# A graph network on one core: four-head softmax done as two pairs, four weight subtractions on GpSimd, and a residual added by TensorE

## The chip, the core and the metric

One core of a Trainium2 chip. It has five engines with a queue of instructions each: TensorE (PE in the rows; PEld is its weight load), VectorE (DVE), ScalarE (ACT), GpSimd (POOL) and SyncE (SP, which here only issues transfers). Each queue runs in order; queues wait for each other through semaphores. On-chip data lie in SBUF, products land in the eight banks of PSUM. The metric is the time of one execution on the device, in microseconds (us).

## What is computed

Four graph blocks run one after the other over 128 nodes of 768 features; each ends in a residual sum and a layer norm. The change touches the last block only (the "deep block"). Cut to that block:

```python
def gat_conv(x, W, a_src, a_dst, bias, heads, out_ch, concat):
    xl = (x @ W).reshape(n, heads, out_ch)
    e = leaky_relu(alpha_src[src] + alpha_dst[dst], 0.2)   # alpha_* = sum(xl * a_*, -1), per head
    e = exp(e - segment_max(e, dst)[dst])
    alpha = e / (segment_sum(e, dst)[dst] + 1e-16)
    out = segment_sum(xl[src] * alpha[:, :, None], dst)    # + bias
h = relu(layer_norm(gat_conv(x, W1, ..., heads=4, out_ch=256), g1, be1))
h1 = h + (x @ Wr1 + br1)                                   # 128 x 1024
h = layer_norm(gat_conv(h1, W2, ..., heads=1, out_ch=768), g2, be2)
x = layernorm(x + h + (h1 @ Wr2 + br2))
```

## The kernel before

The edges become a dense 128x128 matrix of counts, so a softmax over edges is a masked softmax over 128 columns for each head (`e4`), and an aggregation is a product with the transposed weights (`alphaT4`). Nothing is scheduled by a planner: the order on each engine is the order in which its block of the code is written.

**Weights.** All matrices stream in as units of 128x1536 numbers into a ring (`load`, `follow`, on SP). Products that need high precision use a unit as two parts: ScalarE rounds it to its high part (`late_high`, a cast), a subtraction writes the low part (`late_low`, 128x1536, on VectorE), and TensorE adds three products, high by high, high by low and low by high (`late_products`, passes "high" and "low"). The deep block's matrices are W1 = `U_G1` (units 54 to 57), Wr1 = `U_R1` (used whole, in 4-byte products), W2 = `U_G2` (62 to 65) and Wr2 = `U_R2` (66 to 69). In `U_G2` and `U_R2` the first two units hold the columns of half 0, the other two those of half 1.

**The deep block, first half ("g1").** TensorE: transposes of x, product with W1 (halves of 512 columns, two heads each; `g1_proj`), then `residual` (x @ Wr1, eight chunks c of six products, banks A[2] and A[3], `r1_proj` after chunks 3 and 7) with the logits, the transposes of alpha and the aggregation set in between, then eight transposes of the normalised rows. ScalarE copies a half of the projection out (`copy_h`, `conv_h`), copies logits (`raw_logits`), takes exponentials, copies alphaT, and casts units 62 to 65 in between. VectorE weighs each half with the attention vectors (`terms_of`), writes the diagonals for the logits, takes leaky ReLU, maximum, sums and quotients for all four heads at once (`attention`), has the subtractions of units 62 to 65 in between and behind, and then takes the statistics of the aggregated rows (`bn_stats`), normalises them, and adds the residual (`deep_sum`, L1520; each of eight sums reads PSUM, a column and one SBUF tensor).

**Second half ("g2").** TensorE: W2 in "high" over both halves, "low" over both, then `second_residual` for half 0, the logits, rows of biases, `second_residual` for half 1 in parts, the aggregation (`g2_agg`). VectorE: low parts of the activations (L1533), units 66 and 67, the weighing, the softmax with units 68 and 69 in between, statistics, and two layer norms. It adds Wr2's product to x itself (`add_residual`, L1545), once before the statistics and once in the last norm.

**GpSimd** builds a few constants early on, and then only raises a variance to the power -0.5 for each layer norm (`reciprocal_deviation(n)`, L379, nine of them). SP loads units 63 to 66 behind `g1_proj`, in order.

Of the kernel before, what the change touches and what calls it, by code (L numbers as in the profile page):

```python
# [13 lines left out]
P = 128  # L14
# [6 lines left out]
HC = 3  # L21
# [33 lines left out]

LATE = [*range(U_V, U_V + 3), *range(U_WO, U_WO + 3), *range(U_G1, U_R1), *range(U_G2, U_END)]

# [42 lines left out]
CONV = {"c1": 0, "c2": 1, "g1": 2, "g2": 3}  # L100
# [6 lines left out]
def gnn_kernel(nc, x_in, src_in, dst_in, edge_in, stream_in, cols_in, rows_in, blk_in, blka_in, att_in, out):  # L107
    ctx = ExitStack()
    with ctx:
# [249 lines left out]
        def _(pool):  # L359
# [34 lines left out]
            for n in range(LAYERS + 6):  # L394
                reciprocal_deviation(n)
# [3 lines left out]
        def _(pe):  # L399
# [49 lines left out]
            def late_products(u0, bank_, parts_, chunks, half, w, passes=("high", "low"), ready=None, ks=None,  # L449
# [4 lines left out]
                for which in passes:  # L454
                    for k in ks:
# [5 lines left out]
                        if which == "high":  # L461
                            if (b % UNIT == 0 or k == ks[0]) and u in LATE:
                                pe.wait_ge(sem("late_low"), LATE.index(u) + 1)
# [337 lines left out]
            for c in range(KC):  # L801
                if c % HC == 0:
                    pe.wait_ge(sem("conv_h"), 2 * CONV["c1"] + c // HC + 1)
# [7 lines left out]
            for half in range(2):  # L811
                pe.wait_ge(sem("conv_h"), 2 * CONV["c2"] + half + 1)
# [3 lines left out]

            x_transposes(2)
            for half in range(2):
                late_products(U_G1, A[half], (act_high, act_low), KC, half, 512, stop=True, ready=None if half else (
                    lambda which, k: pe.wait_ge(sem("act_" + which), 2 * LAYERS + 3 + k // HC)  # L820
                    if k % HC == 0 else None)).then_inc(sem("g1_proj"), 1)
            pe.wait_ge(sem("actT"), 10)
# [14 lines left out]

            residual(range(2))
# [4 lines left out]
            pe.wait_ge(sem("conv_alphaT"), CONV["g1"] + 1)  # L843
            for half in range(2):
                pe.wait_ge(sem("conv_h"), 2 * CONV["g1"] + half + 1)
                for h in (2 * half, 2 * half + 1):
                    mm = pe.matmul(T[half][:, (h % 2) * O3:(h % 2 + 1) * O3], alphaT4[:, h, :],
                                   h_nat[:, h * O3:(h + 1) * O3], start=False, stop=True, skip_group_check=True)
                mm.then_inc(sem("g1_agg"), 1)
            residual([6, 7])  # L850
            for c in range(K3):
# [35 lines left out]
            for i in range(2):  # L887
                pe.wait_ge(sem("conv_h"), 2 * CONV["g2"] + i + 1)
# [6 lines left out]
        def _(act):  # L895
# [138 lines left out]
            def copy_h(banks, w, half, name):  # L1034
                act.wait_ge(sem(name + "_proj"), half + 1)
# [43 lines left out]
            copy_actT(2 * LAYERS + 8)  # L1079
            copy_h(A[0:2], 512, 0, "g1")  # L1080
# [27 lines left out]
        def _(v):  # L1108
# [362 lines left out]
            def terms_of(heads, name, w):  # L1471
# [3 lines left out]
                for half in range(2):  # L1475
                    v.wait_ge(sem("conv_h"), 2 * CONV[name] + half + 1)
# [153 lines left out]
```

## Time and profile before

| | |
|---|---|
| median of three runs | 269.21 us (266.90, 269.21, 272.17) |
| the profiled execution, its own time | 266.95 us |
| its span, first to last instruction | 265.2 us |
| the deep block in it, from the first product with W1 | 207.4 to 265.2 us |
| mean granted clock of TensorE | 0.983 of full speed |

A profile is one execution. Its time is 1.75 us more than the span, which lies around the instructions. Busy shares are averages over all four blocks; the change is read from the last 58 us, where rows give start and length of single instructions. TensorE's records overlap their neighbours, so its pace is read from the distance between starts. A 4-byte (f32) product is recorded as two matmuls, a transpose or a product of high and low parts as one.

### The profile page before, as it was taken

The numbers are of one execution on the slowest core, as the hardware profiler recorded it, in microseconds if no ns is written. First come the engines' busy times: TensorE is split into PE (matmuls) and PEld (weight loads), VectorE is DVE, ScalarE is ACT, GpSimd is POOL, SyncE is SP. The second block draws the span as 40 slices with busy tenths as digits, with TensorE's granted clock in tenths as the row PEclk, the third lists the DMA queues.
The fourth block names the chain that finished last, engine by engine and source line by source line (L and its number), as shares of the span: only waits on it lengthen the run. The fifth ranks groups of instructions, "written<-read, shape, count | busy, mean of one in ns | idle before, by whom it ended". The sixth has DMA issues, their size and how long they took to land.

```text
span 265.2 us, 3812 instructions
## 1 busy us (share of the span) xinstructions
PE 243.3 (92%) x1328; PEld 190.7 (72%) x1339; DVE 211.8 (80%) x449; ACT 122.2 (46%) x174; POOL 16.3 (6%) x32
## 2 busy tenths in 40 slices
PE   8998999999999999999987999899999999779980
PEld 4586887689868986795875959466654788669850
DVE  0977898789968996999998987977654258889965
ACT  3263594829472956325564015751421337267100
POOL 4005600000000000000000000000000000000000
PEclk9999999999999999999999999999999999979995
DMA  7999989953995498999739480044251029000001
GB/s 262 418 338 373 418 322 342 355 202 155 353 358 188 171 352 355 402 422 410 317 126 422 167 331 28 0 190 146 79 202 79 0 100 377 0 2 0 0 1 59
DMA packets 12571, 58.50 MB, mean 221 GB/s; under 512 B 2630, under 2 KB 3078, under 8 KB 12422
## 3 DMA queue, kind: packets, MB, share of 16 engines
q1 hardware_dynamic: 12556, 58.30, 57.2%
q8 instruction: 9, 0.15, 0.2%
q14 instruction: 6, 0.05, 0.0%
HBM read 57.82 MB, written 0.47 MB: 220 GB/s over the span
## 4 chain that ended last, share of the span: by engine, by line
PE 46%; DVE 31%; issue 7%; ACT 5%; DMA 5%; SPq 2%; POOL 2%; DVEq 1%; POOLq 0%; ACTq 0%
PE bank L430 6%; DVE lows L1143 5%; PE bank L602 5%; PE bank L595 5%; DVE nodes L1308 4%; PE bank L597 4%; PE bank L467 4%; DMA blka<-in_blka 4%; PE bank L469 4%; PE bank L471 3%; DVE highs L1341 3%; POOL rstd L379 2%; PE bank L412 2%; DVE norm L1204 1%; DMA region<-in_rows 1%
## 5 line engine op out<-in xcount | busy, mean ns | idle before, releaser
L1143 DVE TENSOR_TENSOR lows<-ring,highs 128x1536 fp32r<-128x1536 f32 x30 | 51.7, 1757 | 0.7 <-ACT highs L908 0.3
L908 ACT CAST highs<-ring 128x1536 fp32r<-128x1536 f32 x30 | 42.6, 1485 | 8.4 <-DMA ring<-in_stream 8.4
L595 PE MATMUL bank<-highs,act_parts 128*128 128x384 f32 x108 | 38.1, 353 | 2.1 <-ACT act_parts L954 0.8
L597 PE MATMUL bank<-lows,act_parts 128*128 128x384 f32 x108 | 36.3, 336 | 0.0
L403 PE MATMUL bank<-warm 128*128 128x512 bf16 x106 | 28.0, 401 | 2.3 <-POOL warm L360 1.3
L430 PE MATMUL bank<-ring,actT 128*128 128x384 f32 x72 | 24.7, 494 | 0.0
L595 PEld LDWEIGHTS bank<-highs,act_parts 128*128 128x128 f32 x108 | 20.3, 188 | 5.6 <-issue 2.1
L973 ACT CAST lows<-ring 128x1536 fp32r<-128x1536 f32 x14 | 20.3, 1485 | 7.5 <-PE bank L471 5.1
L467 PE MATMUL bank<-lows,act_parts 128*128 128x384 f32 x56 | 20.6, 368 | 0.1
L602 PE MATMUL bank<-highs,act_parts 128*128 128x384 f32 x108 | 20.7, 336 | 0.0
L597 PEld LDWEIGHTS bank<-lows,act_parts 128*128 128x128 f32 x108 | 20.3, 188 | 0.0
L430 PEld LDWEIGHTS bank<-ring,actT 128*128 128x128 f32 x72 | 13.6, 194 | 9.1 <-issue 1.0
L403 PEld LDWEIGHTS bank<-warm 128*128 128x128 bf16 x115 | 10.9, 102 | 12.8 <-issue 2.5
L602 PEld LDWEIGHTS bank<-highs,act_parts 128*128 128x128 f32 x108 | 18.8, 188 | 0.1
L379 POOL TENSOR_TENSOR rstd<-veps,mhalf 128x1 f32<-128x1 f32 x9 | 4.9, 550 | 225.6 <-DVE veps L1196 157.9
L1341 DVE TENSOR_TENSOR highs<-ring,lows 128x1536 fp32r<-128x1536 f32 x10 | 17.3, 1752 | 1.1 <-ACT lows L973 1.1
L469 PE MATMUL bank<-lows,act_parts 128*128 128x384 f32 (+1 forms) x40 | 14.8, 371 | 0.0
L469 PE MATMUL bank<-highs,act_parts 128*128 128x384 f32 x40 | 13.6, 341 | 0.0
L1036 ACT COPY h_nat<-bank 128x384 f32<-128x384 f32 (+1 forms) x8 | 4.0, 506 | 19.7 <-PE bank L430 10.5
L1308 DVE CUSTOM_DVE_ANT_0 nodes<-ring,pair 128x384 f32<-128x384 f32 x24 | 11.9, 554 | 0.1
L467 PEld LDWEIGHTS bank<-lows,act_parts 128*128 128x128 f32 x56 | 11.2, 201 | 0.9 <-issue 0.3
L1308 DVE CUSTOM_DVE_ANT_0 nodes<-ring,att_c 128x384 f32<-128x384 f32 x24 | 11.8, 552 | 0.0
(228 smaller groups left out, 434.9 us busy)
## 6 DMA issues: line engine op xcount, KB each, us to landing
ring<-in_stream SPq DMA_DIRECT2D x65, 768.0 KB, 6.7
ring<-in_edge SPq DMA_DIRECT2D x2, 768.0 KB, 8.5
region<-in_att SPq DMA_DIRECT2D x1, 1024.0 KB, 4.2
att_c<-in_att SPq DMA_DIRECT2D x1, 768.0 KB, 15.6
pair<-in_att SPq DMA_DIRECT2D x1, 768.0 KB, 8.7
region<-in_att SPq DMA_DIRECT2D x1, 768.0 KB, 6.2
ring<-in_edge SPq DMA_DIRECT2D x1, 640.0 KB, 10.3
x<-in_x SPq DMA_DIRECT2D x1, 384.0 KB, 3.1
```

Of the source, the lines that this page charges most:

```text
L403: pe.matmul(bank_[:, :], warm[:, 0:P], warm[:, :], start=True, stop=True)
L430: mm = pe.matmul(bank_[:, 0:w], lhsT[:, k, :], ring[:, o:o + w], start=(k == 0), stop=(stop and k == chunks - 1))
L467: pe.matmul(bank_[:, 0:w], high[:, k, :], rounded(wh, w), start=(k == 0 and not after_rows), stop=False)
L469: mm = pe.matmul(bank_[:, 0:w], high[:, k, :], rounded(wl, w), start=False, stop=False)
L595: pe.matmul(bank_[:, 0:HALF], high, highs_r[:, b:b + HALF], start=(k == 0), stop=False)
L597: pe.matmul(bank_[:, 0:HALF], high, lows_r[:, b:b + HALF], start=False, stop=False)
L602: pe.matmul(bank_[:, 0:HALF], low, highs_r[:, b:b + HALF], start=False, stop=False)
L908: act.copy(highs_r[:, u], ring[:, u]).then_inc(sem("weight_high"), 1)
L973: act.copy(rounded(high_place(u), UNIT), ring[:, place(u):place(u) + UNIT]).then_inc(sem("late_high"), 1)
L1143: v.tensor_tensor(lows_r[:, u], ring[:, u], highs_r[:, u].bitcast(F32), ALU.subtract).then_inc(sem("weight_low"), 1)
L1308: v.tensor_tensor_reduce(junk_of_two(), ring[:, at:at + HALF], att[name][:, i * D + half * HALF:i * D + (half + 1) * HALF], 1.0, 0.0, ALU. ...
L1341: v.tensor_tensor(rounded(place(u), UNIT), ring[:, place(u):place(u) + UNIT], rounded(high_place(u), UNIT).bitcast(F32), ALU.subtract).the ...
```

## The change

In the first half of the deep block the four heads are handled as two pairs. Each pair has its own logits, copy, maximum, exponentials, sums, transposes and aggregation, on all engines, and the first pair starts between the two passes of the projection of the second half. VectorE keeps units 62, 63, 66 and 67; units 64, 65, 68 and 69 (`POOL_LOWS`) are subtracted by GpSimd, in its queue behind the power for g1's norm and ahead of the last two. Unit 63 is subtracted between the two `bn_stats`. The residual chunks are spread anew, with chunk 7 behind the transposes of the normalised rows. In the second half x is added by TensorE (identity times x, into A[2] and A[3]), and VectorE's last step reads that sum from PSUM.

```diff
+POOL_LOWS = [U_G2 + 2, U_G2 + 3, U_R2 + 2, U_R2 + 3]
...
@@ gpsimd
-            for n in range(LAYERS + 6):
+            for n in range(LAYERS + 4):
+                reciprocal_deviation(n)
+            for u in POOL_LOWS:
+                pool.wait_ge(sem("late_high"), LATE.index(u) + 1)
+                pool.tensor_tensor(rounded(place(u), UNIT), ring[:, place(u):place(u) + UNIT],
+                                   rounded(high_place(u), UNIT).bitcast(F32), ALU.subtract
+                                   ).then_inc(sem("pool_low"), 1)
+            for n in range(LAYERS + 4, LAYERS + 6):
                 reciprocal_deviation(n)
@@ tensor
+            def pair_logits(p):
+
+                pe.matmul(G[0][:, 0:2 * P], identb[:, :], mask2[:, 0:2, :].rearrange("p h n -> p (h n)"),
+                          start=True, stop=False)
+                pe.wait_ge(sem("conv_diag"), CONV["g1"] + p + 1)
+                pe.matmul(G[0][:, 0:2 * P], onesf[:, :], diag4[:, 2 * p:2 * p + 2, :].rearrange("p h n -> p (h n)"),
+                          start=False, stop=True).then_inc(sem("conv_logits"), 1)
...
+            late_products(U_G1, A[1], (act_high, act_low), KC, 1, 512, ["high"])
+            pair_logits(0)
+            late_products(U_G1, A[1], (act_high, act_low), KC, 1, 512, ["low"], stop=True).then_inc(sem("g1_proj"), 1)
+            pe.wait_ge(sem("actT"), 10)
             residual(range(2))
-            logits(G[0], H3, "g1")
-            residual(range(2, 6))
+            pe.wait_ge(sem("conv_raw"), CONV["g1"] + 1)
+            pair_logits(1)
             first_rows(T, "g1b", 0, 512, stop=True)
-            alpha_transposes(G[1], H3, "g1")
...
-            residual([6, 7])
+            residual([2])
+            pair_transposes(0)
+            residual([3])
+            pair_aggregate(0)
+            pair_transposes(1)
+            residual([4])
+            pair_aggregate(1)
+            residual([5, 6])
             for c in range(K3):
...
+            residual([7])
...
-                return add_row(A[2 + half], "ln2b", half * HALF, HALF, stop=half == 0)
+                add_row(A[2 + half], "ln2b", half * HALF, HALF, stop=False)
+                return pe.matmul(A[2 + half][:, 0:HALF], ident[:, :], x[:, half * HALF:(half + 1) * HALF],
+                                 start=False, stop=half == 0)
@@ scalar
             copy_h(A[0:2], 512, 0, "g1")
+            pair_raw(0)
             copy_h(A[0:2], 512, 1, "g1")
-
+            pair_exponentials(0)
             late_high(U_G2)
-            raw_logits(H3, "g1")
+            pair_raw(1)
+            copy_pair_alphaT(0)
+            pair_exponentials(1)
             late_high(U_G2 + 1)
-            exponentials(H3, "g1")
+            copy_pair_alphaT(1)
             late_high(U_G2 + 2)
-            copy_alphaT(H3, "g1")
             late_high(U_G2 + 3)
@@ vector
-            terms_of(H3, "g1", 512)
-            attention(H3, "g1", True, in_logits=(U_G2,), in_exponentials=(U_G2 + 1,))
-            for u in range(U_G2 + 2, U_R2):
-                late_low(u)
...
+            terms_of(H3, "g1", 512, [0])
+            pair_diagonals(0)
+            pair_maximum(0)
+            terms_of(H3, "g1", 512, [1])
+            pair_diagonals(1)
+            pair_alpha(0)
+            pair_maximum(1)
+            late_low(U_G2)
+            pair_alpha(1)
             for half in range(2):
                 v.wait_ge(sem("g1_agg"), half + 1)
                 step(v.bn_stats(stats[:, 6 * half:6 * half + 6], T[half][:, :]))
+                if half == 0:
+                    late_low(U_G2 + 1)
...
-            attention(1, "g2", True, in_logits=(U_R2 + 2,), in_exponentials=(U_R2 + 3,))
-
-            def add_residual(half):
-                v.wait_ge(sem("r2_proj"), half + 1)
-                s = slice(half * HALF, (half + 1) * HALF)
-                step(v.tensor_tensor(x[:, s], A[2 + half][:, 0:HALF], x[:, s], ALU.add))
-
-            add_residual(0)
+            attention(1, "g2", True)
...
-                if half == 1:
-                    add_residual(1)
-                step(v.scalar_tensor_tensor(x[:, s], norm[:, s], rstd[:, 0:1], x[:, s], ALU.mult, ALU.add))
+                v.wait_ge(sem("r2_proj"), half + 1)
+                step(v.scalar_tensor_tensor(x[:, s], norm[:, s], rstd[:, 0:1], A[2 + half][:, 0:HALF],
+                                            ALU.mult, ALU.add))
```

`pair_raw`, `pair_exponentials`, `copy_pair_alphaT`, `pair_diagonals`, `pair_maximum` and `pair_alpha` are the old steps, written for two heads.

The order on TensorE before, from the low pass of the projection's second half (bank1) to the residual behind the aggregation (bank2 and bank3 take the residual, bank6 logits, bank7 transposes, bank4 and bank5 the aggregation):

```order
L471 MATMUL bank1<-highs,act_parts 128x512 x6
L832 MATMUL bank2<-actT,ring 128x128 x12
L772 MATMUL bank6<-mask2,identb 128x512
L778 MATMUL bank6<-region,onesf 128x512
L832 MATMUL bank2<-actT,ring 128x128 x12
L832 MATMUL bank3<-actT,ring 128x128 x12
L412 MATMUL bank4<-row3,ones3 128x512
L412 MATMUL bank5<-row3,ones3 128x512
L785 MATMUL bank7<-ident,region 128x128 x4
L847 MATMUL bank4<-h_nat,region 128x256 x2
L847 MATMUL bank5<-h_nat,region 128x256 x2
L832 MATMUL bank3<-actT,ring 128x128 x12
```

The same place of the change, up to the aggregation of the first pair:

```order
L849 MATMUL bank6<-mask2,identb 128x256
L852 MATMUL bank6<-region,onesf 128x256
L487 MATMUL bank1<-highs,act_parts 128x512 x6
L841 MATMUL bank2<-actT,ring 128x128 x12
L849 MATMUL bank6<-mask2,identb 128x256
L852 MATMUL bank6<-region,onesf 128x256
L428 MATMUL bank4<-row3,ones3 128x512
L428 MATMUL bank5<-row3,ones3 128x512
L841 MATMUL bank2<-actT,ring 128x128 x6
L859 MATMUL bank7<-ident,region 128x128 x2
L841 MATMUL bank2<-actT,ring 128x128 x6
L867 MATMUL bank4<-h_nat,region 128x256 x2
```

Logits of two heads now stand ahead of the low pass, those of the other two behind two residual chunks, and the first aggregation has four residual chunks ahead of it instead of six.

VectorE before, from the quotients of the softmax to g1's norm (the two subtractions of L1341 are units 64 and 65):

```order
L1468 TENSOR_SCALAR region<-region,small 128x128 x4
L1341 TENSOR_TENSOR highs<-ring,lows 128x1536 x2
L1514 BN_STATS stats<-bank4 128x6
L1514 BN_STATS stats<-bank5 128x6
L1195 BN_AGGR mv<-stats 128x2
L1196 TENSOR_SCALAR veps<-mv 128x1
```

The same place of the change (the one subtraction is unit 63):

```order
L1603 TENSOR_SCALAR region<-region,small 128x128 x2
L1617 BN_STATS stats<-bank4 128x6
L1408 TENSOR_TENSOR highs<-ring,lows 128x1536
L1617 BN_STATS stats<-bank5 128x6
L1262 BN_AGGR mv<-stats 128x2
L1263 TENSOR_SCALAR veps<-mv 128x1
```

Units 64 and 65 have left the queue here, and 63 has moved in between the statistics.

GpSimd's whole queue in the change behind its early constants (L388 is the power; the seventh is g1's):

```order
L391 MEMSET region 128x1536
L392 MEMSET region 128x1536
L399 COPY region<-wlr 64x6x128 x4
L388 TENSOR_TENSOR rstd<-veps,mhalf 128x1 x7
L407 TENSOR_TENSOR highs<-ring,lows 128x1536 x4
L388 TENSOR_TENSOR rstd<-veps,mhalf 128x1 x2
```

Before, the nine powers stood there in one run; now the four subtractions stand between the seventh and the eighth.

## Rows read from the trace of the kernel before

**Rows 1.** The page's first part: busy time, share of the span, instructions

```profile
PE 243.3 (92%) x1328; PEld 190.7 (72%) x1339; DVE 211.8 (80%) x449; ACT 122.2 (46%) x174; POOL 16.3 (6%) x32
```

**Rows 2.** The chain that ended last, 190 to 266: start, length, what

```profile
228.98 0.71 DVE highs L1341
...
230.65 0.70 DVE stats L1514
...
233.17 0.82 DVE norm L1204
...
235.49 0.57 PE bank L467
...
248.49 0.28 PE bank L778 x2
...
253.88 0.66 PE bank L889 x2
```

**Rows 3.** Timeline of TensorE in the first half: start, length, instructions

```profile
215.54 2.84 PE L832 MATMUL bank<-actT,ring 128*128 128x128 f32 x24
218.61 1.13 PE L778 MATMUL bank<-region,onesf 128*128 128x512 f32 x2 [0.23 <-DVE region L1444]
...
225.03 0.60 PE L412 MATMUL bank<-row,ones 3*128 3x512 bf16 x2
226.29 0.66 PE L785 MATMUL bank<-ident,region 128*128 128x128 f32 x4 [0.67 <-DVE region L1468]
227.63 1.99 PE L847 MATMUL bank<-h_nat,region 128*128 128x256 f32 x8 [0.68 <-ACT region L1057]
...
234.04 1.37 PE L854 MATMUL bank<-ident,norm 128*128 128x128 f32 x8 [1.74 <-DVE norm L1204]
```

**Rows 4.** Timelines of VectorE and ScalarE, 205 to 266

```profile
216.36 0.43 DVE L1481 CUSTOM_DVE_ANT_0 nodes<-h_nat,region 128x256 f32<-128x256 f32 x1 [2.55 <-ACT h_nat L1036]
...
220.95 0.69 DVE L1207 SCALAR_TENSOR_TENSOR region<-region 128x512 f32<-128x512 f32 x1 [0.72 <-ACT region L1045]
...
225.37 0.87 DVE L1468 TENSOR_SCALAR region<-region,small 128x128 f32<-128x128 f32 x4
...
235.08 2.72 DVE L1520 SCALAR_TENSOR_TENSOR act_parts<-bank,cols,hidT 128x128 fp32r<-128x128 f32 x8 [0.38 <-ACT hidT L1094]
...
241.24 3.42 DVE L1341 TENSOR_TENSOR highs<-ring,lows 128x1536 fp32r<-128x1536 f32 x2
...
247.47 0.29 DVE L1442 TENSOR_SCALAR region<-ident,small 128x128 f32<-128x128 f32 x1
...
258.95 0.56 DVE L1545 TENSOR_TENSOR x<-bank,x 128x384 f32<-128x384 f32 x1
...
237.27 5.63 ACT L973 CAST lows<-ring 128x1536 fp32r<-128x1536 f32 x4
```

**Rows 5.** The ring between 214 and 226: SP's loads of units 63 to 66, landing

```profile
L240 SPq DMA_DIRECT2D ring<-in_stream x4: 328/422/720, 215.7 to 217.1; - x4
...
DMA to landing us min/median/max: 4.2/6.4/8.5
```

**Rows 6.** Early on, GpSimd beside VectorE: ns min/median/max, starts; a timeline row

```profile
L390 POOL COPY region<-wlr x1: 1766/1766/1766, 25.4 to 25.4; 64x768 f32<-64x768 f32 x1
L390 POOL COPY region<-wlr x1: 2242/2242/2242, 27.2 to 27.2; 64x768 f32<-64x768 f32 x1
L390 POOL COPY region<-wlr x2: 821/824/826, 29.5 to 30.4; 64x768 f32<-64x768 f32 x2
L1143 DVE TENSOR_TENSOR lows<-ring,highs x30: 1743/1750/1955, 24.7 to 111.3; 128x1536 fp32r<-128x1536 f32 x30
26.83 1.96 DVE L1143 TENSOR_TENSOR lows<-ring,highs 128x1536 fp32r<-128x1536 f32 x1 [0.34 <-ACT highs L908]
L1221 DVE COPY lncol<-cols x3: 158/159/452, 30.8 to 84.3; 128x6 f32 x3
```

**Rows 7.** A window: PE, PEld, DVE, ACT, POOL busy (instructions), PEclk, DMA share, GB/s

```profile
235.00:240.00 5.00, 4.92 (x21) 4.68 (x20) 4.82 (x16) 5.00 (x9) 0.00 (x0) 0.66 0.02 3
```

More of the change, by code:

```diff
@@ L52, in place, with low_signal @@
     return (0 if u < U_Q else u // REGION % 2) * REGION * UNIT + u % REGION * UNIT
+POOL_LOWS = [U_G2 + 2, U_G2 + 3, U_R2 + 2, U_R2 + 3]
 LATE = [*range(U_V, U_V + 3), *range(U_WO, U_WO + 3), *range(U_G1, U_R1), *range(U_G2, U_END)]
+def low_signal(u):
+    if u in POOL_LOWS:
+        return "pool_low", POOL_LOWS.index(u) + 1
+    return "late_low", [v for v in LATE if v not in POOL_LOWS].index(u) + 1
 def high_place(u):
@@ L99 @@
 ATT_AT = {"c1": (0, 2 * D), "c2": (2 * D, 2 * D), "g1": (4 * D, 2 * D3), "g2": (4 * D + 2 * D3, 2 * D)}
-CONV = {"c1": 0, "c2": 1, "g1": 2, "g2": 3}
+CONV = {"c1": 0, "c2": 1, "g1": 2, "g2": 4}
+CONV_H = {"c1": 0, "c2": 2, "g1": 4, "g2": 6}
 W_START, W_WEIGHTS, W_EDGES, W_NORM, W_PROB, W_BLOCK, W_COPY, W_B1 = 6, 3, 4, 10, 4, 12, 2, 6
@@ L811, in _ @@
             for half in range(2):
-                pe.wait_ge(sem("conv_h"), 2 * CONV["c2"] + half + 1)
+                pe.wait_ge(sem("conv_h"), CONV_H["c2"] + half + 1)
                 pe.matmul(A[half][:, 0:HALF], alphaT4[:, 0, :], h_nat[:, half * HALF:(half + 1) * HALF],
@@ L815, in _ @@
                 add_row(A[half], "c2b", half * HALF, HALF).then_inc(sem("c2_agg"), 1)
[L817 to L822, printed above, removed]
             def residual(cs):
@@ new lines, in pair_transposes, with pair_aggregate @@
+            def pair_transposes(p):
+                pe.wait_ge(sem("conv_alpha"), CONV["g1"] + p + 1)
+                for h in range(2):
+                    mm = pe.transpose(G[1][:, h * P:(h + 1) * P], e4[:, 2 * p + h, :], ident[:, :])
+                mm.then_inc(sem("conv_alphaT_psum"), 1)
+            def pair_aggregate(p):
+                pe.wait_ge(sem("conv_h"), CONV_H["g1"] + p + 1)
+                pe.wait_ge(sem("conv_alphaT"), CONV["g1"] + p + 1)
+                for h in range(2):
+                    mm = pe.matmul(T[p][:, h * O3:(h + 1) * O3], alphaT4[:, 2 * p + h, :],
+                                   h_nat[:, (2 * p + h) * O3:(2 * p + h + 1) * O3], start=False, stop=True,
+                                   skip_group_check=True)
+                mm.then_inc(sem("g1_agg"), 1)
@@ new lines, in _ @@
+            x_transposes(2)
+            late_products(U_G1, A[0], (act_high, act_low), KC, 0, 512, stop=True, ready=lambda which, k: pe.wait_ge(
+                sem("act_" + which), 2 * LAYERS + 3 + k // HC) if k % HC == 0 else None).then_inc(sem("g1_proj"), 1)
+            late_products(U_G1, A[1], (act_high, act_low), KC, 1, 512, ["high"])
+            pair_logits(0)
+            late_products(U_G1, A[1], (act_high, act_low), KC, 1, 512, ["low"], stop=True).then_inc(sem("g1_proj"), 1)
+            pe.wait_ge(sem("actT"), 10)
@@ L838, in _ @@
             residual(range(2))
-            logits(G[0], H3, "g1")
-            residual(range(2, 6))
+            pe.wait_ge(sem("conv_raw"), CONV["g1"] + 1)
+            pair_logits(1)
             first_rows(T, "g1b", 0, 512, stop=True)
-            alpha_transposes(G[1], H3, "g1")
[L843 to L849, printed above, removed]
@@ L1469, in attention, with terms_of @@
                 ins.then_inc(sem("conv_alpha"), 1)
-            def terms_of(heads, name, w):
+            def terms_of(heads, name, w, halves=range(2)):
                 v.wait_ge(sem(name + "_att_in"), 16)
                 o = 2 * w // heads if heads > 1 else w
-                for half in range(2):
-                    v.wait_ge(sem("conv_h"), 2 * CONV[name] + half + 1)
+                for half in halves:
+                    v.wait_ge(sem("conv_h"), CONV_H[name] + half + 1)
                     for i in range(2):
```

46 lines of the change are left out of this document (43 added, 3 removed).

## The prediction

> **What bounds it now.** The page's shares [rows 1] only say that TensorE and VectorE are both nearly full and GpSimd is empty; they don't say who ends last in the stage that is changed. So the second view is the chain that ended last, over the deep block. It runs through VectorE where the first half ends: a weight subtraction up to 229.7, the statistics at 230.65, the norm at 233.17, and only then TensorE's product with W2 at 235.49; from there it is TensorE's, up to the logits at 248.49 and the aggregation at 253.88 [rows 2]. The statistics wait for subtractions that no one needs yet: the aggregation on TensorE started at 227.63 and took 1.99, and TensorE then filled in residual chunks and stood still for 1.74 before it could transpose the normalised rows at 234.04 [rows 3]. The third view, the timelines of VectorE and ScalarE, gives the prices of the steps that move [rows 4]. The fourth looks far away from the change, at the only place where GpSimd reads SBUF for a while beside VectorE [rows 6].
>
> **Step 1, first half.** On TensorE the logits of four heads (1.13, L778) become two of 0.57. The first pair's stand ahead of the low pass of the projection, so the residual starts at 216.1 instead of 215.54, and so do `g1_proj` and VectorE's weighing of the second half: 216.9 instead of 216.36. From 216.1 TensorE does two residual chunks (24 records, 2.7), logits 0.57, bias rows 0.60, a chunk 1.35, transposes of two heads 0.33, a chunk, the first aggregation 0.9 (half of L847), and stands at 223.9; then transposes 0.33, a chunk, the second aggregation: 226.5, or about 227.0 with the wait for the second alpha [rows 3]. VectorE: between 216.36 and 226.24 (end of L1468) it stood still once, for 0.72, so weighing, diagonals, two subtractions and the softmax were 9.2 of work [rows 4]. In the change the same stretch has 0.35 less of diagonals and 0.7 less of leaky ReLU and maximum (half of 0.69 each, the maximum put alike; the first pair's are done while TensorE is in the low pass), 0.5 more for a second round of sums and reciprocals (my estimate, three short steps), and the first `bn_stats`, 0.70 [rows 2]. That is 9.3: done at 226.2, just ahead of TensorE. The second alpha comes 2.4 before that end, at 223.8, and TensorE asks at 223.9. So the second `bn_stats` starts at 227.0; 0.7 for it and 1.1 from its end to the norm (before: 232.1 to 233.17 [rows 2]) put the norm at 228.8, **4.4 earlier**. ScalarE's smaller steps lie beside these; if its in-order queue holds back one alphaT, a chunk of 1.35 is TensorE's cover. SP's loads of units 63 to 66 follow `g1_proj`, 0.57 later: the last, issued at 217.1, landed by 225.6 [rows 5], now 226.2, and ScalarE casts it at 232.9; the cover is wide, and a unit that came later than that would delay its subtraction alone.
>
> **Step 2, to the second logits.** TensorE ends chunks 5 and 6 at 229.7, transposes up to 231.0 (second half of the norm), then chunk 7: 232.4. The last four of the eight `deep_sum` need chunk 7, so they end at 232.4 + 1.4 = 233.8 instead of 237.8 (235.08 + 2.72): of the 4.4 VectorE keeps 4.0 [rows 4]. W2 on TensorE starts at 232.4 instead of 235.49. Before, the clock averaged 0.66 in 235 to 240 [rows 7], behind the idle 1.74: about two thirds of that stretch at the lower of its two levels, 1.2 of 2.4 GHz, and 1.7 of full-speed time lost. TensorE now has no such hole here. From W2's start to the second logits it needed 13.0 [rows 2], so 11.3 at full clock: 243.7. VectorE's diagonal for them ended at 247.76 (L1442 [rows 4]); 4.0 earlier that is also 243.7. The logits move from 248.49 to 243.8, **-4.7**.
>
> **Step 3, x by TensorE.** Two 4-byte products of 384 columns, 0.66 each like L889 [rows 2], stand ahead of the aggregation on an engine that ends last there: **+1.35**. Of VectorE's two sums one was hidden in its wait for the aggregation and gives nothing; the other (0.56 and a wait, L1545 [rows 4]) stood in the last chain: **-0.6**. The subtractions of units 68 and 69 leave VectorE's second softmax, which TensorE's pass covered: 0. Without anything else the sum is -4.7 + 1.35 - 0.6 = -3.95.
>
> **Step 4, GpSimd beside VectorE.** The rows show how these two share SBUF. GpSimd's copy of 64x768 takes 0.82 alone. The one issued at 25.4, with 1.1 left of a VectorE subtraction, took 1.77; the one at 27.2, with 1.57 left, took 2.24: each waited out nearly all of it. And the other way: VectorE's subtraction that began at 26.83, with 0.35 left of the first copy, took 1.96 instead of 1.75, and a VectorE copy of six columns, 0.16 otherwise, took 0.45 from 30.8 on, and so ended at 31.25 with GpSimd's last copy (30.4 + 0.83) [rows 6]. Whoever holds keeps it to the end of its instruction. The Trainium skill, "SBUF — State Buffer", section "Who interferes with whom", says the same as a rule: a VectorE instruction with two SBUF inputs and a GpSimd instruction that reads SBUF block each other fully, the later one waiting. By that rule, as by the rows, the four moved subtractions are not free.
>
> No row has a two-input GpSimd subtraction. The copy reads 768 columns once in 0.82; 1536 columns of two inputs are four times that reading: 3.3, which I take. Lower end: both inputs read side by side, 1.64. Upper end: the copies cover 64 partitions; if 128 cost double, 6.6. (The Trainium skill, "GPSIMD Engine Reference", section "Performance versus the Vector engine", has 4497 ns for an addition of 2048 columns; an estimate of 3.4 for 1536. With it the sum grows by 0.2; no run shows it yet.)
>
> Units 64 and 65 run from 228.8 to 235.4. VectorE is then at the norm and `deep_sum`, with one SBUF tensor each, and the delayed rows are none of that kind; TensorE needs 64 at 235.2 and 65 at 236.6. In time. Unit 68 needs ScalarE's third cast: the casts start 4.4 earlier, at 232.9, and take 1.4 each [rows 4], so GpSimd asks at 237.1. VectorE's next two-input work is units 66 and 67, which began at 241.24 [rows 4], now 237.2 at the earliest. GpSimd is ahead, and 66 waits about 3.1. GpSimd's unit 69 then waits for 66, and 67 for 69: another 3.1. What is queued behind them is the weighing of the second half and the diagonal, and TensorE waits for both: second residual, then logits, at 249.9 (243.7 + 2 x 3.1) instead of 243.8. **+6.1.**
>
> **Step 5, clock.** TensorE then stands still for about 1.7, 3.4 and 1.0 within ten us. Before, a hole of 1.74 cost 1.7 of clock behind it [rows 3, 7]. I take half of that on the pass up to the aggregation, which TensorE bounds: **+0.8** (ends 0 and 1.7).
>
> **Sum.** -3.95 + 6.1 + 0.8 = +2.95. On the profiled execution, 266.95, that is 269.9. The median of the runs shown is 2.26 above that execution, and the runs spread over 5.3, so I put the time between the two, 1.1 higher: **271.0**, about 1% above before.
>
> **Rivals.**
> *No wait between GpSimd and VectorE* for these instructions: step 4 falls away, -3.95, that is 263.0 on the profiled execution, 264.1 on my base. For it: only short copies were seen to block. Against it: both directions are seen [rows 6], and the rows agree with full blocking to 0.2.
> *VectorE keeps its place*: deep_low, 66, 67 and the weighing follow each other without a gap, and if VectorE's next instruction comes ahead of a waiting GpSimd, unit 68 falls behind the weighing, starts some 0.9 before the diagonal would end (243.7) and blocks it until 246.1; the logits come 2.7 later than without a wait, and what 69 blocks then, a leaky ReLU, has TensorE's pass as cover. -3.95 + 2.7 = -1.2, and +0.8 of clock: 267.7 on my base. The rows don't say who wins when one engine asks back to back; asked 0.1 apart, the order can also go this way.
> *GpSimd's subtraction is longer*, and the change is slower by over 2%: each us more stands twice in VectorE's queue, so from 4.5 on (2.4 more than the sum) it is +5.4; and there unit 65 comes too late for TensorE's half 1 as well. 273.5 and up. For it: the upper end, and an output type (fp32r) that GpSimd writes nowhere in the trace. Against it: VectorE's time goes by columns, not partitions.
>
> **Chances.** Full waits near 3.3 (the forecast): 0.54, its own range 268.3 to 274 (price from 2.3 to 4.0, clock, base). VectorE keeps its place 0.16, no wait 0.18, longer subtraction 0.12. The range 264.0 to 275.0 leaves out the lower half of the no-wait case and the far part of the last, 2 in 10 with what I haven't seen. 2% of 269.21 is 5.4, about what a measurement of this kernel can tell from no change, since its three runs differ by that. Faster by more needs the no-wait case with 1.4 more than its sum: 0.06. Slower: most of the longer subtraction and the forecast's upper end: 0.18. Within: 0.76.
>
> **What would show it.** Step 1: g1's norm near 229 (233.17 before). Step 2: W2 on TensorE from 232.4, granted clock 1.00 there. Step 3: two products of 384 columns with x, 0.66 each. Step 4: GpSimd's subtractions of 3.3, and VectorE's 66 and 67 near 4.9 each instead of 1.75, if the wait is within their record; the second diagonal at 249.9. Step 5: a lower clock between 243 and 253. I am wrong if units 66 and 67 take 1.75 back to back (then the time is 4 shorter than before), or if GpSimd's rows are far from 3.3.

## The result and the profile after

The changed kernel takes 271.62 us in the median of ten runs (270.20 to 276.09), the kernel before beside it 268.83: 1.0133 times the time, with an interval of 1.0084 to 1.0182, about 3.6 us slower. (The ratio leaves out executions that are over 1.5% above the fastest of their kernel, so it is not the quotient of the two medians, which are 2.79 apart.) The profiled execution has a span of 270.3 us. The busy shares say almost nothing, as before [rows 1]; only GpSimd has doubled, by the four subtractions. The page's first part after:

```profile
PE 245.1 (91%) x1336; PEld 190.2 (70%) x1346; DVE 212.7 (79%) x448; ACT 122.2 (45%) x175; POOL 30.4 (11%) x36
```

What stands ahead of the deep block is not touched, but its length differs between executions. So all that follows is counted from the start of the first product with W1. TensorE's timeline has it at 207.19 before (not at 207.4, as the table of the kernel before says) and at 209.22 after:

```profile
207.19 0.50 PE L467 MATMUL bank<-highs,act_parts 128*128 128x512 f32 x1
209.22 0.50 PE L483 MATMUL bank<-highs,act_parts 128*128 128x512 f32 x1
```

Counted so, the rest of the span is 58.01 us before and 61.08 after: **+3.07**, where the sum was +2.95. Spans are given to 0.1 us, so such a length is sure to about 0.05 and a difference of two to about 0.1. The chain that ended last, after (start, length, what), is to be held against [rows 2]; the 2.03 by which the block starts later is to be taken off:

```profile
231.16 1.54 DVE norm L1271 x2
...
239.65 3.98 DVE act_parts L1638
...
245.48 4.75 DVE highs L1408 x2
...
252.72 0.49 PE bank L794 x2
...
255.03 0.84 PE bank L916 x2
...
259.90 1.30 PE bank L932 x4
```

The norm comes 4.04 earlier (231.16 against 233.17), the second logits 2.20 later (252.72 against 248.49), the aggregation 3.99 later (259.90 against 253.88), the end 3.07 later. (The chain counts a product from the end of the one before it. By the starts in the timelines, 248.33 and 252.72, the logits come 2.36 later.) So all that the first half gained, and more, is lost between the norm and the logits, and the chain has VectorE there: the low part of `deep_sum` (L1638) and the subtractions (L1408). The timelines of VectorE and of GpSimd in that stretch (start, length, instruction, idle before):

```profile
233.07 1.32 DVE L1625 SCALAR_TENSOR_TENSOR act_parts<-bank,cols,hidT 128x128 fp32r<-128x128 f32 x4 [0.39 <-ACT hidT L1161]
...
236.97 1.61 DVE L1638 TENSOR_TENSOR act_parts<-norm,act_parts 128x512 fp32r<-128x512 f32 x1
238.50 1.11 DVE L1625 SCALAR_TENSOR_TENSOR norm<-bank,cols,hidT 128x128 f32<-128x128 f32 x4
239.65 3.97 DVE L1638 TENSOR_TENSOR act_parts<-norm,act_parts 128x512 fp32r<-128x512 f32 x1
243.54 6.70 DVE L1408 TENSOR_TENSOR highs<-ring,lows 128x1536 fp32r<-128x1536 f32 x2
```

```profile
231.09 6.93 POOL L407 TENSOR_TENSOR highs<-ring,lows 128x1536 fp32r<-128x1536 f32 x2
239.61 7.34 POOL L407 TENSOR_TENSOR highs<-ring,lows 128x1536 fp32r<-128x1536 f32 x2 [1.59 <-ACT lows L1016]
```

In the kernel before, a low part of `deep_sum` took 0.69:

```profile
240.63 0.69 DVE L1533 TENSOR_TENSOR act_parts<-norm,act_parts 128x512 fp32r<-128x512 f32 x1
```

GpSimd's units 64 and 65 take 6.93 together, 3.5 each. The first low part on VectorE, asked at 236.97, ends with 1.61 instead of 0.69, since GpSimd's unit 65 runs up to 238.0. GpSimd takes unit 68 at 239.61, and VectorE asks for the second low part at 239.65, 0.04 later: 3.97 instead of 0.69. GpSimd's unit 69 then waits for that, and VectorE's unit 66 for unit 69: the pair 66 and 67 takes 6.70 instead of 3.42 [rows 4]. VectorE stood for 0.9 + 3.3 + 3.3 = 7.5, none of it shown as idle. The `deep_sum` beside GpSimd's 64 and 65, with one SBUF tensor, a column and PSUM, cost what they did (four in 1.32 here, eight in 2.72 before [rows 4]).

The longest waits of TensorE from 226 to 262 (total us, times, longest), its products between the first two of them, and four windows (columns as in [rows 7]):

```profile
PE bank L487 <- DVE act_parts L1638: 2.7, 1, 2.7
PE bank L483 <- DVE highs L1408: 1.1, 1, 1.1
PE bank L794 <- DVE region L1509: 0.7, 1, 0.7
```

```profile
243.67 3.81 PE L487 MATMUL bank<-lows,act_parts 128*128 128x384 f32 x12 [2.68 <-DVE act_parts L1638]
248.62 0.44 PE L483 MATMUL bank<-lows,act_parts 128*128 128x384 f32 x1 [1.14 <-DVE highs L1408]
```

```profile
235.00:240.00 5.00, 5.00 (x31) 5.00 (x30) 4.93 (x14) 5.00 (x6) 3.41 (x2) 1.00 0.00 0
240.00:245.00 5.00, 2.32 (x11) 2.00 (x10) 5.00 (x2) 0.95 (x2) 5.00 (x2) 0.92 0.00 0
245.00:250.00 5.00, 3.86 (x16) 3.31 (x15) 5.00 (x2) 0.92 (x2) 1.95 (x1) 0.74 0.00 0
250.00:255.00 5.00, 4.29 (x24) 3.15 (x22) 3.45 (x15) 0.77 (x2) 0.00 (x0) 1.00 0.00 0
```

TensorE was busy for 2.32 of the five us after 240. Its clock did fall, to 0.92 and 0.74 on average, but where it is hidden: the twelve products that took 3.81 ended 1.14 ahead of the subtraction that TensorE needed next. Where TensorE sets the end again, from 250 on, the clock is 1.00.

### The profile page after: what moved, and what is told of

It is laid out like the page before. It is cut to its first block, busy times and chain, and to the rows that moved or that the text cites. A ratio compares the mean times of both kernels' runs of the same rounds, so it can differ in the third digit from the quotient of the medians.

```text
span 270.3 us, 3831 instructions
## 1 busy us (share of the span) xinstructions
PE 245.1 (91%) x1336; PEld 190.2 (70%) x1346; DVE 212.7 (79%) x448; ACT 122.2 (45%) x175; POOL 30.4 (11%) x36
## 4 chain that ended last, share of the span: by engine, by line
PE 45%; DVE 33%; issue 7%; DMA 6%; ACT 4%; SPq 2%; POOL 2%; DVEq 1%; POOLq 0%; ACTq 0%
PE bank L446 6%; DVE lows L1210 5%; PE bank L618 5%; PE bank L611 4%; DVE nodes L1375 4%; PE bank L613 4%; DMA blka<-in_blka 4%; DVE highs L1408 4%; PE bank L487 3%; PE bank L841 3%; PE bank L428 2%; DVE norm L1271 2%; PE bank L483 2%; PE bank L485 2%; POOL rstd L388 2%
## 5 line engine op out<-in xcount | busy, mean ns | idle before, releaser
L613 PE MATMUL bank<-lows,act_parts 128*128 128x384 f32 x108 | 36.3, 336 | 0.0
L419 PE MATMUL bank<-warm 128*128 128x512 bf16 x106 | 27.3, 393 | 2.3 <-POOL warm L369 1.3
L388 POOL TENSOR_TENSOR rstd<-veps,mhalf 128x1 f32<-128x1 f32 x9 | 5.0, 551 | 212.8 <-DVE veps L1263 145.1
L483 PE MATMUL bank<-lows,act_parts 128*128 128x384 f32 x56 | 20.0, 357 | 1.2 <-DVE highs L1408 1.1
L487 PE MATMUL bank<-lows,act_parts 128*128 128x384 f32 x56 | 12.9, 373 | 2.7 <-DVE act_parts L1638 2.7
L407 POOL TENSOR_TENSOR highs<-ring,lows 128x1536 fp32r<-128x1536 f32 x4 | 14.3, 3586 | 1.6 <-ACT lows L1016 1.6
L485 PE MATMUL bank<-lows,act_parts 128*128 128x384 f32 (+1 forms) x40 | 14.1, 353 | 0.0
L1408 DVE TENSOR_TENSOR highs<-ring,lows 128x1536 fp32r<-128x1536 f32 x6 | 13.5, 2299 | 0.1
```

Source lines behind the costliest of these rows:

```text
L419: pe.matmul(bank_[:, :], warm[:, 0:P], warm[:, :], start=True, stop=True)
L483: pe.matmul(bank_[:, 0:w], high[:, k, :], rounded(wh, w), start=(k == 0 and not after_rows), stop=False)
L485: mm = pe.matmul(bank_[:, 0:w], high[:, k, :], rounded(wl, w), start=False, stop=False)
L487: mm = pe.matmul(bank_[:, 0:w], low[:, k, :], rounded(wh, w), start=False, stop=(stop and k == chunks - 1))
L613: pe.matmul(bank_[:, 0:HALF], high, lows_r[:, b:b + HALF], start=False, stop=False)
L1408: v.tensor_tensor(rounded(place(u), UNIT), ring[:, place(u):place(u) + UNIT], rounded(high_place(u), UNIT).bitcast(F32), ALU.subtract).the ...
```

## The experiments

Two theories. **Collision**: the change is worth about 4 us, and GpSimd's units 68 and 69 take 6.6 away, because a VectorE instruction with two SBUF inputs and a GpSimd instruction that reads SBUF exclude each other. **Other loss**: the waits only stand where time would be lost anyway, and the 3 us come from x on TensorE or from the clock. All were counted from W1's first product to the end of the span ("block"); the ratio is that of times to the kernel before.

| kernel | ratio to before (95%) | block, us |
|---|---|---|
| before; a second profile of it (before_again, one run, 266.66 us) | 1 | 58.01; 57.10 |
| changed kernel | 1.0133 (1.0084 to 1.0182) | 61.08 |
| r2_vector | 0.9895 (0.9860 to 0.9930) | 54.47 |
| x_vector | 1.0124 (1.0075 to 1.0172) | 60.07 |
| r2_x_vector | 0.9881 (0.9824 to 0.9938) | 53.73 |
| pool_after_diag | 0.9989 (0.9959 to 1.0020) | 57.89 |
| pool_memset | one run, 264.21 us | 54.46 |
| pool_halves | one run, 279.80 us | 67.24 |
| no_pool | 0.9963 (0.9925 to 1.0002) | 56.89 |
| g2_pool_only | 0.9959 (0.9917 to 1.0002) | 57.22 |
| x_tensor_only | 1.0017 (0.9972 to 1.0063) | 57.52 |
| x_behind_agg | 0.9825 (0.9785 to 0.9866) | 53.11 |

**r2_vector: units 68 and 69 back on VectorE.**

```diff
-POOL_LOWS = [U_G2 + 2, U_G2 + 3, U_R2 + 2, U_R2 + 3]
+POOL_LOWS = [U_G2 + 2, U_G2 + 3]
...
-            attention(1, "g2", True)
+            attention(1, "g2", True, in_logits=(U_R2 + 2,), in_exponentials=(U_R2 + 3,))
```

> Units 68 and 69 are subtracted by VectorE again (as in the kernel before), GpSimd keeps 64 and 65; nothing else of the change is undone. Theory (GpSimd's two subtractions for the second residual make VectorE stand): deep_low 2 falls from 3.97 to 0.69 us, unit 66 from 5.03 to 1.75, and the second logits end 6.6 earlier; VectorE gets 2 x 1.75 of own subtractions, but later, where the exponentials and TensorE's transposes are waited for. About 6 us faster than the changed kernel, 3 faster than before. Rival (the waits only take the place of time that VectorE would have lost anyway, or the clock falls somewhere else): within 2 us of the changed kernel.

The block is 6.61 shorter, and the ratio falls by 0.0238, 6.4 us. (Ahead of the block this profile has a granted clock of 0.74 from 20 to 40 us; in the block it is 1.00 up to TensorE's last products.) VectorE's timeline, and TensorE's logits, 36.94 behind W1's first product at 215.13:

```profile
245.56 0.69 DVE L1638 TENSOR_TENSOR act_parts<-norm,act_parts 128x512 fp32r<-128x512 f32 x1
246.17 3.42 DVE L1408 TENSOR_TENSOR highs<-ring,lows 128x1536 fp32r<-128x1536 f32 x2
...
252.07 0.49 PE L794 MATMUL bank<-region,onesf 128*128 128x128 f32 x2 [0.26 <-DVE region L1509]
```

Both long waits are gone, the logits come 6.56 earlier (43.50 in the changed kernel), and the time is 2.8 below before. The collision theory holds: its 6.6 are there in full, and more than the whole loss of 3.6 hangs on where two subtractions run.

**pool_memset: GpSimd only writes.** In place of units 68 and 69 it runs four memsets, and leaves those two low parts out of the computation.

```diff
+                if u >= U_R2:
+                    pool.memset(rounded(place(u), UNIT).bitcast(F32), 0.0).then_inc(sem("pool_zero"), 1)
+                    pool.wait_ge(sem("pool_zero"), u - U_R2 - 1)
+                    ins = pool.memset(rounded(place(u), UNIT).bitcast(F32), 0.0)
...
```

> For units 68 and 69 GpSimd reads nothing: it writes each unit's place twice with zeros (an estimate of 2.8 us a unit from nothing but its copies' rate in the rows), at the same point of its program as the subtraction; those two low parts are left out of the computation, everything else is as in the changed kernel. Theory A (VectorE's two-input instruction and GpSimd's reading instruction exclude each other): deep_low 2 takes 0.69, units 66 and 67 1.75 back to back, and counted from the first product of W1 the block ends at 54.5 instead of 61.1. Theory B (any long GpSimd instruction on SBUF does it): deep_low 2 and unit 66 still stand, for 1.4 to 2.8 each, and the end is between 57 and 60.

The timelines of VectorE and GpSimd:

```profile
238.38 0.69 DVE L1643 TENSOR_TENSOR act_parts<-norm,act_parts 128x512 fp32r<-128x512 f32 x1
238.99 3.42 DVE L1413 TENSOR_TENSOR highs<-ring,lows 128x1536 fp32r<-128x1536 f32 x2
```

```profile
238.31 1.39 POOL L408 MEMSET highs<- 128x1536 f32 x1 [1.55 <-ACT lows L1021]
239.75 1.39 POOL L410 MEMSET highs<- 128x1536 f32 x1
241.08 1.39 POOL L408 MEMSET highs<- 128x1536 f32 x1
242.53 1.39 POOL L410 MEMSET highs<- 128x1536 f32 x1
```

GpSimd works from 238.31 to 243.92 beside the same three VectorE instructions, and none is a hundredth longer. So it isn't GpSimd's being busy that blocks, nor its writing, but its reading. The block, 54.46, is that of r2_vector, where VectorE has the two subtractions inside its softmax: there they cost nothing. The Trainium skill, "SBUF — State Buffer", section "Who interferes with whom", says this too: a GpSimd instruction that only writes does not contend with a VectorE instruction of two SBUF inputs; the trace agrees (0.69 and 3.42 here, 3.97 and 6.70 beside a reading one).

**pool_after_diag: the same two subtractions, later.**

```diff
+                if u == U_R2 + 2:
+                    pool.wait_ge(sem("conv_diag"), CONV["g2"] + 1)
```

> GpSimd still subtracts 68 and 69, but waits until VectorE has built the second diagonal before it starts. Theory (the price is paid for where the subtractions fall, not for the subtractions): deep_low 2 takes 0.69, unit 66 1.75, and TensorE has the second diagonal 6.6 earlier; VectorE then stands later, at the leaky ReLU and at the sums of the exponentials, some 2.5 each, of which about half is hidden behind TensorE: about 4 us faster than the changed kernel. Rival (whatever VectorE does beside them, 6.6 is lost): within 1 us of the changed kernel.

It is 3.9 us faster than the changed kernel by the ratios and 3.19 by the block, where about 4 was expected. The timelines of GpSimd and VectorE, where they now meet:

```profile
244.88 6.91 POOL L409 TENSOR_TENSOR highs<-ring,lows 128x1536 fp32r<-128x1536 f32 x2 [8.16 <-DVE region L1511]
```

```profile
245.79 2.70 DVE L1276 SCALAR_TENSOR_TENSOR region<-region 128x128 f32<-128x128 f32 x1 [0.98 <-ACT region L1091]
248.52 0.29 DVE L1523 TENSOR_REDUCE small<-region 128x1 f32<-128x128 f32 x1
249.28 2.67 DVE L1528 CUSTOM_DVE_ANT_0 region<-region,cnt_self 128x128 f32<-128x128 f32 x1 [0.47 <-ACT region L1098]
```

Two instructions of 0.29, which read two tensors or one twice, stand for 2.4 each; the maximum between them, with one input, does not, though GpSimd runs. None of these tensors is one that GpSimd reads, so it isn't the ring that they contend for. So the price of a subtraction on GpSimd is paid wherever VectorE wants two inputs; what it costs the kernel depends on who waits. Here TensorE had work for a part of it, then waited 1.63 for the softmax, and the aggregation ran at a lower clock. Window from 44 us behind W1's first product:

```profile
251.91:255.91 4.00, 3.19 (x9) 2.28 (x10) 1.10 (x6) 0.27 (x1) 0.00 (x0) 0.65 0.00 0
```

**pool_halves: who goes next.** Each GpSimd subtraction in two of 768 columns.

```diff
+                for h in range(2):
+                    o, n = h * UNIT // 2, UNIT // 2
+                    ins = pool.tensor_tensor(rounded(place(u) + o, n), ring[:, place(u) + o:place(u) + o + n],
+                                             rounded(high_place(u) + o, n).bitcast(F32), ALU.subtract)
...
```

> The changed kernel, with each of GpSimd's four subtractions cut into two of 768 columns. Theory A (the two engines take turns, whoever has waited goes next): deep_low 2 and unit 66 wait 1.7 each instead of 3.3, but unit 67 and the weighing now wait too, and the block ends within 1 us of the changed kernel's 61.1. Theory B (VectorE, once it has its turn, keeps it as long as its next instruction is ready): deep_low 2 waits 1.7, units 66 and 67 run back to back in 1.75 each, GpSimd's second half of unit 68 comes only behind them, and the end is near 58 to 59. A half takes 1.73.

VectorE's timeline, then GpSimd's four halves of units 68 and 69, then all eight by their source line (count, ns min/median/max, first and last start):

```profile
241.47 2.08 DVE L1640 TENSOR_TENSOR act_parts<-norm,act_parts 128x512 fp32r<-128x512 f32 x1
...
243.47 6.71 DVE L1410 TENSOR_TENSOR highs<-ring,lows 128x1536 fp32r<-128x1536 f32 x2
250.09 2.19 DVE L1550 CUSTOM_DVE_ANT_0 nodes<-h_nat,region 128x384 f32<-128x384 f32 x1
```

```profile
241.15 10.72 POOL L409 TENSOR_TENSOR highs<-ring,lows 128x768 fp32r<-128x768 f32 x4 [1.30 <-ACT lows L1018]
```

```profile
L409 POOL TENSOR_TENSOR highs<-ring,lows x8: 1812/1877/3363, 232.6 to 248.5; 128x768 fp32r<-128x768 f32 x8
```

They alternate one for one: the second low part waits 1.4 for the first half, units 66 and 67 1.6 each, the first weighing 1.6, and GpSimd's last halves take up to 3.36 instead of 1.81. Theory A holds for the turns, and theory B (VectorE keeps its turn) falls, though VectorE had its next instruction ready each time. The logits come at 43.55, as in the changed kernel (43.50). But the end is 6 us later than the changed kernel's, within 1 of which theory A had put it. TensorE stood for 1.07, 0.96, 1.65 and 2.34, and then, with no wait left, its clock was at the lower level up to the aggregation:

```profile
250.00:255.00 5.00, 2.43 (x14) 2.14 (x15) 4.18 (x11) 0.17 (x1) 1.87 (x1) 1.00 0.00 0
255.00:260.00 5.00, 5.00 (x14) 2.24 (x14) 1.48 (x7) 0.60 (x2) 0.00 (x0) 0.54 0.00 0
260.00:265.00 5.00, 5.00 (x14) 3.33 (x15) 0.00 (x0) 0.00 (x0) 0.00 (x0) 0.50 0.00 0
```

From logits to aggregation it took 11.9 us, and 7.0 in the changed kernel. So the lower level cost 5 us here, and in the changed kernel nothing that the rows show, because there it fell and rose again ahead of a wait. This is one execution; that the four waits brought the clock down is read from the order of events and not tested.

**x_vector, r2_x_vector, x_tensor_only: the input x.** In the first two VectorE adds x again (a part of the edit is shown; VectorE's two additions come back as in the kernel before), in the third the same edit is made the other way round in the kernel before:

```diff
-                add_row(A[2 + half], "ln2b", half * HALF, HALF, stop=False)
-                return pe.matmul(A[2 + half][:, 0:HALF], ident[:, :], x[:, half * HALF:(half + 1) * HALF],
-                                 start=False, stop=half == 0)
+                return add_row(A[2 + half], "ln2b", half * HALF, HALF, stop=half == 0)
```

> The input x is added by VectorE again, after the last product, and TensorE's two products with x are left away; the subtractions stay on GpSimd. Theory (two products of 0.84 on TensorE, which sets the end there, against one VectorE addition of 0.57 that the path lost): 1.1 us faster than the changed kernel. Rival (TensorE's products lie beside a wait and are free): 0.6 us slower.

> Both undone: units 68 and 69 on VectorE and x added by VectorE; what is left of the change is the softmax in two pairs of heads with units 64 and 65 on GpSimd. Theory: the two sums add, 6 to 7.7 us faster than the changed kernel and 3 to 4.6 faster than before. Rival (one of the two was worth nothing): as r2_vector alone or as x_vector alone.

> The kernel before with one part of the change alone: x added by TensorE. Theory (two products of 0.84 on TensorE's path, one addition of 0.57 off VectorE's tail): the block ends 0.7 to 1.1 later, 58.7 to 59.1, which the time (some 0.3 to 0.4% slower) can hardly show. Rival (in this order of work the products lie beside a wait): 0.6 earlier, 57.4.

By the block x on TensorE costs 1.01 (61.08 to 60.07) and 0.74 (54.47 to 53.73); the time can't show it (ratios 0.0009 and 0.0014 apart, with intervals of 0.005). x_tensor_only is inconclusive in time, 1.0017, and its block, 57.52, is shorter than that of the first profile of before, which looks like the rival. But in this execution the clock was 1.00 up to the aggregation, and in before's it fell to 0.66 in W2 [rows 7]. Hence a second profile of the kernel before.

**before_again.**

> The kernel before, unchanged, for a second profile. Open is whether the lower clock behind its TensorE hole (granted 0.57 in the four us from 28 us after W1's first product) is there in every execution. If it is: the block ends at 58.0 again. If it comes and goes, as it did not come in x_tensor_only: at full clock the logits come near 40.0 instead of 41.1 and the block ends near 56.7 (57.5 of x_tensor_only less the 0.8 that x by TensorE costs).

The block is 57.10, near the 56.7 of "comes and goes", and the logits are at 39.98 as in x_tensor_only. Windows of this second profile:

```profile
227.80:231.80 4.00, 3.54 (x11) 2.93 (x12) 2.93 (x3) 1.77 (x2) 0.00 (x0) 0.63 0.00 0
231.80:235.80 4.00, 3.86 (x31) 3.43 (x30) 2.85 (x7) 0.65 (x2) 0.55 (x1) 0.95 0.00 0
235.80:239.80 4.00, 3.92 (x24) 3.64 (x23) 3.90 (x13) 4.00 (x9) 0.00 (x0) 1.00 0.02 4
```

This time the lower level fell into the first aggregation, behind TensorE's two waits of 0.68 for the four-head softmax, where VectorE's subtractions hide it (norm at 26.01, as at 25.98 before); in the first profile it fell into W2 and cost about 1. Against this execution x on TensorE costs 0.4 by the block (the aggregation starts 1.40 later, at 47.01 instead of 45.61, and the tail is shorter), and the change costs 3.98.

**no_pool and g2_pool_only: what units 64 and 65 on GpSimd, and the two pairs, are worth.**

```diff
-POOL_LOWS = [U_G2 + 2, U_G2 + 3, U_R2 + 2, U_R2 + 3]
+POOL_LOWS = []
...
+            late_low(U_G2 + 2)
+            late_low(U_G2 + 3)
...
```

> GpSimd subtracts nothing: 64 and 65 are on VectorE again, behind the eight deep_sum of the high part, 68 and 69 as in r2_vector; two pairs of heads and x by TensorE as in the changed kernel. Theory: 2 x 1.75 of VectorE's time come back on the path to the second logits, less 0.9 that deep_low 1 waits for GpSimd's unit 65: 2.6 slower than r2_vector, so the block ends at 57.1 counted from W1's first product, 4.0 before the changed kernel, and the time is some 0.4% below before. Rival (units 64 and 65 on GpSimd are worth nothing): as r2_vector, 54.5.

> The kernel before, four heads at a time and x added by VectorE, with one part of the change alone: units 64 and 65 on GpSimd. Theory: about 1.5 faster than before (3.5 of VectorE's subtractions gone, less what deep_low waits for GpSimd and what TensorE needed anyway), the block ends near 56.5 against 58.0; the difference to r2_x_vector (53.7), about 2.8, is what the two pairs of heads are worth. Rival (GpSimd's part is the whole gain and the pairs are worth nothing): near 53.7.

The edit shown is that of no_pool. Its result: 2.42 longer than r2_vector by the block (2.6 expected), 1.8 by the ratios: of VectorE's 3.5 for two subtractions the path gets back what is left when the 0.9 that the first low part waits for unit 65 is taken off. g2_pool_only gained 0.8 by the block where 1.5 was expected, and 1.1 by the ratios (0 to 2.2); its block, 57.22, is no shorter than the second one of before. The lower clock fell into its aggregation too, 3.11 instead of 1.99, and now nothing hides it; VectorE's statistics wait for TensorE:

```profile
233.23 0.70 DVE L1527 BATCH_NORM_STATS2 stats<-bank 128x6 f32<-128x512 f32 x1 [1.08 <-PE bank L862]
...
234.95 6.95 POOL L406 TENSOR_TENSOR highs<-ring,lows 128x1536 fp32r<-128x1536 f32 x2
```

With two pairs on top (r2_x_vector) it is 53.73, 3.5 less, 2.1 by the ratios. In none of the nine profiles with two pairs did the clock fall ahead of the norm; in two of the four with four heads it did. TensorE stands there for 0.32 once with pairs; four heads had 0.67 and 0.68, and 1.74 behind the norm [rows 3].

**x_behind_agg: a version that beats both.** r2_x_vector, with x of the second half added by TensorE behind the aggregation.

```diff
...
-            second_residual(1, ["high", "low"], range(4, K3)).then_inc(sem("r2_proj"), 1)
+            second_residual(1, ["high", "low"], range(4, K3))
+            pe.matmul(A[3][:, 0:HALF], ident[:, :], x[:, HALF:2 * HALF], start=False, stop=True
+                      ).then_inc(sem("r2_proj"), 1)
...
```

> r2_x_vector (units 68 and 69 on VectorE, x added by VectorE), but x of the second half is added by TensorE, and behind the second aggregation, where TensorE waits for nothing and nobody waits for it for about 1 us. Theory (a product of x costs only ahead of the aggregation; VectorE's tail loses one addition of 0.56): the block ends 0.5 earlier than r2_x_vector's 53.7, at 53.2, and the time is about 1.4% below before. Rival (VectorE then waits for the late product): 53.7 or later.

The block is 53.11, about 0.6 less than r2_x_vector's, and the time 0.9825 of the time before (0.9785 to 0.9866): 262.81 us, 4.7 faster than before and 3% faster than the changed kernel. That it beats r2_x_vector too rests on the block; the intervals of the two ratios overlap.

## Why the prediction was right, step by step

**Steps 1 and 2** held. The norm came 4.04 earlier (4.4), W2 from 232.47 on the old scale (232.4), at clock 1.00. The changed kernel's logits come 2.20 later than before's and r2_vector's 6.56 earlier than the changed kernel's, so without the collision they come 4.36 earlier in the chain's count (4.2 by the timelines); -4.7 was forecast. A part of that is luck of the execution that was profiled: against before_again it would be about 1 less, since the clock hole that I let go there isn't in every execution.

**Step 4**, on which the sign hung, held in mechanism and size: +6.56 against +6.1. The price was 3.45 to 3.5 a subtraction, where four times the copy's reading gave 3.3. The estimate from the Trainium skill, "GPSIMD Engine Reference", section "Performance versus the Vector engine", 3.4, was nearer, and the trace agrees with it. The place was off by one instruction. I had VectorE's low parts of `deep_sum` past before GpSimd asked; GpSimd came 0.04 ahead of the second, so the two waits stood at that and at unit 66, and unit 67 had none. And I had named only the norm and `deep_sum` as VectorE's work beside units 64 and 65. The first low part falls there too and has two SBUF inputs, which is the 0.9. My reason for the others, that none of the delayed rows has one SBUF tensor, was misread: VectorE's copy of six columns in [rows 6] has just one, and was held up for 0.29. That the norm and `deep_sum` go on undisturbed is shown by the changed kernel, not by those rows. The total differs little, as far as the turns explain it, because what counts is two turns of GpSimd in VectorE's queue ahead of the diagonal, whichever instruction takes the wait.

**Step 3** was a little mis-sized. In the chain a product of x takes 0.84, not 0.66, and those of the aggregation 0.65; why those of x, between bias rows, are longer was not tested. But the product behind them is shorter then (0.17 in the chain, 0.37 before), and without the two the aggregation starts 1.59 earlier in x_vector (48.93 against 50.52) and 1.40 in r2_x_vector (42.58 against r2_vector's 43.98). So +1.35 was short by 0.05 to 0.25. The tail gave 0.92, not 0.6: 0.57 of it is the addition; about 0.3 stood before between the two statistics of the aggregation, which start 0.99 apart in both profiles of that kernel and 0.64 to 0.71 apart wherever else the aggregation ran at the full clock, and I did not find out why.

**Step 5** failed. No clock was lost behind the waits in the changed kernel, +0.8 was taken. From logits to aggregation the sum had 1.35 + 0.8 = 2.15, measured 1.79 (1.63 by the timelines), and x alone makes 1.4 to 1.6 of that. In pool_halves the lower level did cost more than my upper end of 1.7, 5 us, with four waits and in one execution. Where it falls is not to be read from a trace of before.

**The base**: I put 1.1 on the profiled execution's 266.95; the median of before came out 1.9 above it, and 266.95 + 1.9 + 3.07 = 271.9 is near the 271.62 measured.

**The rivals.** No wait: refuted by the change itself and by r2_vector. VectorE keeps its place: refuted by pool_halves, where both had asked and turns alternated. A longer subtraction: 3.5, short of 4.5. So the total is right to 0.1 in the block by terms that were off by +0.5 (collision), +0.3 (the rest of steps 1 and 2), -0.4 (x and clock together) and -0.3 (tail). The collision, on which the sign hung, was understood. That the rest cancels so closely is luck, and against the second profile of before the same sum is 1.0 short.

## What to carry to other kernels

Work moved from VectorE to GpSimd is free only beside VectorE instructions that don't wait for it, so look up which come next. Here each one with two SBUF inputs, or with one read twice, that came while GpSimd read SBUF waited to the end of GpSimd's instruction; `deep_sum` and the norm, which read PSUM, and a maximum over one SBUF tensor did not. Counting inputs is not enough, since the copy of six columns in [rows 6], with one SBUF input, waited too: it took 0.45 to 0.47 instead of 0.16 in all eleven profiles in which it began beside GpSimd's last copy. The same subtraction was worth 1.2 us a unit beside `deep_sum` and cost 3.3 beside VectorE's own subtractions. Cutting it in two did not help, since the engines took turns instruction by instruction. And work added to an engine at the end of a chain belongs behind the point that others wait for: two products of x ahead of the aggregation cost 0.4 to 1.0 by the block, VectorE's saving included, and one of them moved behind it saved about 0.6.

## What was not expected of the hardware

TensorE's clock falls in different places in executions of one kernel (to 0.66 in W2 in one profile of before, to 0.63 in its first aggregation in another), so two profiles of the same work can differ by 1 us. And VectorE and GpSimd took turns one for one wherever both kept asking: with 768-column halves VectorE waited 1.4 to 1.6 at each of four instructions in a row, and GpSimd at its halves between them.
